# Two idle transposes of TensorE at thirteen places of layer 1's first scoring step

**Profile.** How to read it: one execution, slowest core, us unless ns; L and a number is a source line. 1 busy time by engine, 2 the same in 40 slices (tenths; PEclk the granted TensorE clock), 3 DMA queues, 4 the chain that set the end, 5 groups by cost and what they waited for, 6 DMA issues and landing times.

```text
span 536.4 us, 9550 instructions
## 1 busy us (share of the span) xinstructions
PE 506.7 (94%) x3272; PEld 386.1 (72%) x3272; DVE 360.6 (67%) x971; ACT 334.3 (62%) x615; POOL 268.3 (50%) x309
## 2 busy tenths in 40 slices
PE   6889999999998999999999999889999998799997
PEld 6756655665654578888888988766767676468886
DVE  4697777777786567757666556977777778527542
ACT  4238677778668655564577454357777776776641
POOL 8185444322431156767878687352452313336781
PEclk9979999999999999999999999979999999999999
DMA  8300000000111021232323232100000000011231
GB/s 262 127 2 0 2 11 0 2 1 1 30 31 30 31 60 59 89 91 88 90 88 97 82 90 88 60 0 2 1 2 1 0 3 0 3 31 59 89 99 39
DMA packets 10414, 24.69 MB, mean 46 GB/s; under 512 B 1664, under 2 KB 3200, under 8 KB 10368
## 3 DMA queue, kind: packets, MB, share of 16 engines
q1 hardware_dynamic: 10368, 24.10, 14.5%
HBM read 23.04 MB, written 1.05 MB: 45 GB/s over the span
## 4 chain that ended last, share of the span: by engine, by line
PE 80%; DVE 9%; ACT 4%; issue 4%; POOL 2%; DMA 0%; POOLq 0%; DVEq 0%; ACTq 0%
PE psum L381 15%; PE psum L383 14%; PE psum L382 14%; PE psum L512 10%; PE psum L535 9%; PE psum L522 8%; PE psum L447 5%; DVE maxes L864 3%; PE psum L387 2%; ACT probsT L1240 2%; PE psum L692 1%; DVE masked_scores L870 1%; PE psum L499 1%; ACT normed L1190 1%; DVE xT_lo L805 1%
## 5 line engine op out<-in xcount | busy, mean ns | idle before, releaser
L1240 ACT ACTIVATE probsT<-psum 128x512 f32<-128x512 f32 (+3 forms) x256 | 128.6, 519 | 65.9 <-PE psum L522 64.3
L1427 POOL TENSOR_TENSOR we_lo<-stage_w,we_hi 128x768 fp32r<-128x768 f32 x46 | 85.2, 1852 | 66.5 <-ACT we_hi L1310 66.0
L512 PE MATMUL psum<-kT,qT 128*128 128x512 f32 (+3 forms) x256 | 106.7, 421 | 11.6 <-DVE maxes L870 4.2
L864 DVE TENSOR_REDUCE maxes<-psum 128x1 f32<-128x512 f32 x128 | 85.7, 686 | 32.8 <-PE psum L512 31.6
L522 PE MATMUL psum<-qT,kT 128*128 128x512 f32 (+3 forms) x256 | 94.6, 380 | 1.9 <-ACT probsT L1240 1.5
L512 PEld LDWEIGHTS psum<-kT,qT 128*128 128x128 f32 x256 | 49.1, 192 | 47.9 <-DVE maxes L864 25.3
L870 DVE CUSTOM_DVE_ANT_0 masked_scores<-psum,causal_mask 128x128 f32<-128x128 f32 (+3 forms) x128 | 60.8, 487 | 25.6 <-PE psum L512 25.3
L381 PE MATMUL psum<-xT_hi,we_hi 128*128 128x512 f32 x184 | 73.7, 401 | 0.0
L383 PE MATMUL psum<-xT_hi,we_lo 128*128 128x512 f32 x184 | 72.6, 395 | 0.0
L382 PE MATMUL psum<-xT_lo,we_hi 128*128 128x512 f32 x184 | 72.3, 393 | 0.0
L1520 POOL TENSOR_TENSOR h_lo<-probsT,h_hi 128x512 fp32r<-128x512 f32 x46 | 60.9, 1324 | 18.3 <-ACT h_hi L1333 18.3
(11 more groups left out here) (183 smaller groups left out, 1033.2 us busy)
## 6 DMA issues: line engine op xcount, KB each, us to landing
stage_w<-in_stream_w SPq DMA_DIRECT2D x46, 384.0 KB, 3.0
stage_qkv<-in_wqkv SPq DMA_DIRECT2D x2, 768.0 KB, 6.4
resid<-in_x SPq DMA_DIRECT2D x2, 512.0 KB, 5.4
out<-resid SPq DMA_DIRECT2D x8, 128.0 KB, 2.5
b_qkv<-in_bqkv SPq DMA_DIRECT2D x2, 384.0 KB, 5.6
stage_wo<-in_wo SPq DMA_DIRECT2D x2, 256.0 KB, 6.6
b_o<-in_bo SPq DMA_DIRECT2D x2, 128.0 KB, 5.7
rope_tables<-in_rope SPq DMA_DIRECT2D x1, 256.0 KB, 8.2
```

The lines of the kernel that those rows point to most:

```text
L512: mm = pe.matmul(PS[:, BANK_S1[u % 2], 0:keys], QT[g % 2][:, h // 2, qt * P:(qt + 1) * P], KT[g % 2][:, h, 0:keys], start=True, stop=True)
L864: dve.tensor_reduce(MX[g % 2][:, h, qt:qt + 1], PS[:, BANK_S1[u % 2], 0:keys], AX.X, ALU.max).then_inc(s1_reduced, 1)
L1240: act.activation(PT[:, u % NRING, q0:SEQ], PS[:, BANK_S2[u % 2], q0:SEQ], ACT.Exp, scale=SCALE).then_inc(exp_done, 1)
L1427: pool.tensor_tensor(WE[n % WRING][1][:, :], stage_w[n % 2][:, :], WE[n % WRING][0][:, :].bitcast(F32), ALU.subtract).then_inc(we_lo, 1)
```

**Old kernel.**

- median of 3 runs: 539.18 us (539.01 to 539.95)
- the profiled execution: 538.39 us
- its span, first to last instruction: 536.4 us
- mean granted clock of TensorE: 0.986
- TensorE matmul, busy: 506.7 us (94%)
- VectorE, busy: 360.6 us (67%)
- ScalarE, busy: 334.3 us (62%)
- GpSimd, busy: 268.3 us (50%)

**Computes.**

```python
x = x + attn0(layernorm(x))      # rotary attention
x = x + moe(layernorm(x))        # 16 experts of 128, top 4, and a shared one
x = x + attn1(layernorm(x))      # causal attention
x = x + ffn(layernorm(x))        # gated, inner width 704
```

```python
scores = jnp.einsum('bhqd,bhkd->bhqk', q, k) * d ** (-0.5)
scores = jnp.where(causal, scores, -inf)
attn = jax.nn.softmax(scores, axis=-1)
out = jnp.einsum('bhqk,bhkd->bhqd', attn, v)
```

**Modification.**

`IDLE_TURNS` transposes of the identity matrix are put ahead of the work of each place from `u == 3` to `u == 15` in layer 1's step `c == -1`, 26 in all. They write 128 columns of the first of the two banks of the transposed scores, which hold nothing at that time, and one wait is put ahead of the first of them.

```diff
+IDLE_TURNS = 2
...
                 for u in range(4 * TPB):
+                    if layer and c == -1 and u >= 3:
+                        if u == 3:
+                            pe.wait_ge(h_done, FFN_FROM)
+                        for _ in range(IDLE_TURNS):
+                            pe.transpose(PS[:, BANK_S2[0], 0:P], ident[:, :], ident[:, :])
                     if has_c and u < 2:
                         scores_t(m, u)
```

**Predicted.** TensorE was taken to bound most of the kernel, but in this step VectorE was the busy engine. Cost 0.6 us minus gain 0.9 us gave -0.3 us, called no measurable change: 538.9 us, range 537.7 to 540.0 us.

**Outcome.** The edit hardly moved the run time (+0.24%).

| | before | after |
|---|---|---|
| median | 539.04 us (22 runs) | 540.33 us (22 runs) |
| ratio to before | | 1.0024, 95% interval 1.0015 to 1.0033 |
| the profiled execution | 538.39 us | 540.76 us |
| its span | 536.4 us | 538.7 us |
| mean granted clock | 0.986 | 0.983 |

The kernel became slower by 0.24%, 1.3 us. The forecast was no measurable change, 538.9 us.

What follows compares the result with a forecast made beforehand.

Steps and rivals of the forecast that it cites:

- The clock: Two transposes a place fill TensorE's gaps, thin stretch 346 to 350 us included, and keep 2.4 GHz through the step.
- The gain: Ahead of the last key turn, full clock shortens two score products, the query turn and key turn by some 0.9 us.
- The cost on the path: Idle transposes delay the path at places 4 and 5 by 0.45 us, at 14 by 0.23: 0.5 to 0.7 us.
- ScalarE's chain: After the last key turn, casts (1.19 us) and table load (1.28 us) before the first exponential shift only as it does.
- TensorE's slack: Behind ScalarE's chain TensorE, slow until about 358 us, has slack, so full clock gives little more there.
- The other side: Two transposes a place don't hold the clock; late ones cost twice, nothing comes back: about +1.3 us, 540.5 us.
- The opposite case: ScalarE's chain counts less than thought, so full clock in the step gives up to 2 us back, 537.3 us.

**Why the prediction was wrong.**

**The main cause.** The change made the kernel slower, 540.33 us against 539.04 us, because six of its 26 idle transposes (those at places 4, 5 and 14) stood on the path and the clock that they were to hold fell nevertheless. With two transposes at each of places 6 to 13 alone the kernel took 539.20 us (ratio 0.9999, 0.9987 to 1.0011); with two at each of places 4, 5, 14 and 15 alone it took 540.57 us (ratio 1.0018, 1.0006 to 1.0030). Counted from its first score product to a mark in the following step, the step was 22.59 us long with the first set, as before the change (22.58 us), 23.46 us with the second, and 23.49 us in the changed kernel. That is 0.9 us of the 1.3 us measured. The other 0.4 us lies within the interval of the ratio (0.8 to 1.8 us), and medians compared at equal mean clock give 0.90 and 1.07 us.

**The clock: the step that failed.** The prediction expected two transposes a place to keep TensorE at 2.4 GHz through the step. In the profiled execution they raised its busy time in the thin stretch from 2.07 to 3.06 of 4 us, and the granted clock still stood at 0.50, the 1.2 GHz level, from 354 to 358 us. The mean clock suggests how often this went so: all 35 runs of before had 0.983 to 0.986, and 16 of the 22 runs of the changed kernel had 0.981 to 0.986. With 35 transposes packed into the gaps, 11 of 12 runs had 0.987 or more, and with four at each place all 12 had 0.989 or more. Both profiled executions had full clock through the step, TensorE being busy 4.00 and 3.90 of 4 us in the thin stretch. So idle transposes can hold the clock, and the amount was too thin. The Trainium skill says in "TensorE: Matmul & The Clock Gate", Part 4 (PE-mode transpose), that full clock doesn't engage for transposes in transpose mode. These runs differ: this kernel's transposes held it in the step, and at its very start, where TensorE ran nothing but transposes, their pace rose from 6 to 12 in a us.

**The gain: mis-sized.** The prediction put 0.9 us on full clock ahead of the last turn of the keys. With the clock held by 35 transposes in the gaps alone, that turn ended 0.55 us earlier and the step 0.56 us earlier. Only the two score products, the turn of the queries and the turn of the keys ran at half clock on the path there: before the change they took 1.88 us from the start of the first product to the end of the key turn, with the clock held 1.30 us. The estimate is about half of 1.88 us, but the key turn's two lengths, 0.71 and 0.46 us, already showed a saving of a third. The products ahead of them, at half clock too, cost nothing: VectorE set the pace there, and the first of these two products started 14.76 us into the step with the clock held and 14.73 us without.

**The cost on the path: right in place, short at place 14.** The 0.45 us forecast for places 4 and 5, handed on by VectorE, measured 0.41 us. Place 14 was priced at 0.23 us at full clock and took 0.42 us at half. The sum, 0.83 us, stands against the forecast 0.5 to 0.7 us.

**ScalarE's chain: right, but TensorE's slack was not there before.** The prediction had the key casts and the table load start only as much earlier or later as the key turn does, and TensorE with slack behind them. The casts, 1.19 us, and the table load, 1.28 us, kept their lengths and moved as a block with the turn ahead of them, by +0.85 us. The slack was near nothing in the kernel before: ScalarE's cast of the queries ended at 358.94 us, and the transposed score product that needs it started at 359.00 us, right behind TensorE's score product of 358.81 us. At full clock it appears: with 35 transposes in the gaps TensorE waited 0.83 us for that cast. So a faster TensorE wins nothing behind the turn (0.55 us there, 0.56 us at the mark), as forecast.

**The other side.** The case that the prediction priced at +1.3 us, transposes that don't hold the clock and nothing comes back, is what happened. Its price was not right by mechanism: the trace shows 0.9 us in the step, and that the medians differ by just 1.3 us is in part luck. The stated range ended at 540.0 us and so left this case, at 540.5 us, out. The chance for slower by over 0.2% was 0.11, too low: no row of the kernel before showed two transposes a place holding the clock. The opposite case, up to 2 us back, is 537.2 us from a time before of 539.18 us, not the 537.3 us that was written.

**What stays open.** In the profiled execution with 35 transposes in the gaps the clock fell later, from 469 us, and cost 0.9 us; with four transposes at each place it didn't. In the changed kernel the 5 runs with a mean clock of 0.990 took 540.47 to 540.63 us, no less than the rest, and no trace of one of them was taken. Whether holding the clock in one thin stretch makes a fall in the next likelier wasn't tried. How much filler is just enough wasn't tried either: between two and four transposes a place, or between 16 and 35 in the gaps, there is no run.

**What to carry to other kernels.**

Filler for the clock belongs only where the engine already waits: find each gap in order of time and size the filler to it. A fixed number per place is too little in a wide gap and a plain cost in a place without one. Before filler is believed in, price what half clock costs on the path, not in busy time: here it was 0.56 us of a step of 22.58 us. Even filler that stood in gaps alone and held the clock through the step gave no sure gain in the times (ratio 1.0001, 0.9985 to 1.0018), as the profiled execution lost it again at half clock further on.

**What the runs showed of the hardware that was not expected.**

Part of the spread between executions of one kernel goes with the clock. Of the 35 runs of before, 22 had a mean clock of 0.983 and a median of 539.49 us, and 10 had 0.986 and 538.48 us (3 more had 0.984 and 539.94 us). The first two differ by 1.0 us, which is as large as the effect under study. The profiled execution of the changed kernel had a granted clock of 0.59 from 25 to 27 us, where the one of before had 1.00. It was late already: the same 56 opening transposes took 7.99 us before and 9.00 us after. The Trainium skill says in "TensorE: Matmul & The Clock Gate", "What's actually happening", that the ramp at the start varies from run to run. These traces agree.

At the start of the trace the clock column doesn't follow the pace. The kernel before, by stretch, while TensorE ran only idle transposes:

```profile
4.00:5.00 1.00, 1.00 (x6) 1.00 (x6) 0.00 (x0) 0.40 (x2) 1.00 (x3) 1.00 0.92 266
...
8.00:9.00 1.00, 1.00 (x12) 1.00 (x11) 0.66 (x5) 0.20 (x1) 0.94 (x4) 1.00 1.00 346
```

Six transposes start in 1 us and later twelve, with the clock given as 1.00 in both. The pace doubled, and transposes were the only work that TensorE did. I read the first row as half clock.
